# Own half steps for every tile of layer 0 under the softmax stage of a fused two-layer kernel

## The edit

The layer-0 work had one table for all engines: a starting half step for each kind of tile and, with few exceptions, one tile a step from there on; PE, ACT and DVE treated a tile in the same step or in the next. Now each engine has a table of its own, with a half step for every tile. The work, the ring and the waits stay as they were. The first query products share step 7 with the last key products, the keys' denominators go from step 9 to 8, the turns of the keys (e) from 10-13 to 11-14, the value products spread over steps 12 to 17, the y products go from 17/18 to 18/19, three of the turns of y stay in 22 and the fourth goes to 24, the film products (f) go from 23-26 to 25, 25, 25, 27, and all four turns of x1 go from 30/31 to 32, the last step. ACT's normalisation of y goes from 21 to 22, behind that step's exponentials. One reciprocal of the attention's row sums (INVERT) comes a step sooner.

```diff
         sc_bank, o_bank = bank[5:7], bank[7]
 
-        S_TURN_X, S_K, S_E, S_Q, S_V, S_TURN_Q, S_QSUM, S_ATT, S_Y, S_NORM_Y, S_TURN_Y, S_F, S_NORM_X1, S_TURN_X1 = (
-            0, 4, 10, 8, 12, 14, 12, 16, 17, 19, 22, 23, 27, 30)
+
+        PE_X, PE_K, PE_Q, PE_E, PE_V = (0, 1, 2, 2), (4, 5, 7, 7), (7, 7, 8, 9), (11, 12, 12, 14), (12, 14, 15, 17)
+        PE_TQ, PE_ATT, PE_Y, PE_TY, PE_F, PE_X1 = (16, 16, 17, 17), 17, (18, 18, 19, 19), (22, 22, 22, 24), (25, 25, 25, 27), (32, 32, 32, 32)
+        ACT_X, ACT_KEXP, ACT_QEXP, ACT_E = (0, 1, 2, 2), (4, 7, 7, 7), (8, 11, 13, 13), (11, 11, 11, 13)
+        ACT_TQ, ACT_VAR_Y, ACT_NORM_Y, ACT_TY, ACT_VAR_X1, ACT_NORM_X1, ACT_X1 = (16, 16, 17, 17), 20, 20, 22, 28, 30, (30, 32, 32, 32)
+        DVE_K, DVE_KSUM, DVE_Q, DVE_QSUM, DVE_V = (3, 4, 6, 6), 8, (8, 9, 10, 11), (13, 14, 16, 16), (13, 13, 16, 17)
+        DVE_ATT, DVE_Y, DVE_YSTAT, DVE_VAR_Y, DVE_INV_Y = 17, (18, 18, 19, 19), (18, 18, 19, 20), 20, 21
+        DVE_F, DVE_FSTAT, DVE_VAR_X1, DVE_INV_X1 = (23, 23, 25, 28), (27, 27, 27, 28), 28, 28
         SLOTS = 1 + H1 * TT
 
-        SCORE, INVERT = {0: 0, 1: 1, 3: 2, 5: 3}, {1: 0, 2: 1, 4: 2, 6: 3}
+        SCORE, INVERT = {0: 0, 1: 1, 3: 2, 5: 3}, {1: 0, 2: 1, 4: 2, 5: 3}
+
+        def at(table, g):
+            return [i for i, half_step in enumerate(table) if half_step == g]
 
         def l0_uses(n, g):
-            return ([((n, "x", g - S_TURN_X), "act")] * (S_TURN_X <= g < S_TURN_X + DC)
-                    + [((n, "e", g - S_E), "act")] * (S_E <= g < S_E + TT)
-                    + [((n, "k", g - S_K), "dve")] * (S_K <= g < S_K + DC)
-                    + [((n, "q", g - S_Q), "dve")] * (S_Q <= g < S_Q + TT)
-                    + [((n, "v", g - S_V), "dve")] * (S_V <= g < S_V + TT)
-                    + [((n, "tq", 2 * (g - S_TURN_Q) + i), "act") for i in range(2) if S_TURN_Q <= g < S_TURN_Q + DC // 2]
-                    + [((n, "att"), "dve")] * (g == S_ATT)
-                    + [((n, "y", 2 * (g - S_Y) + i), "dve") for i in range(2) if S_Y <= g < S_Y + TT // 2]
-                    + [((n, "ty", c), "act") for c in range(DC) if g == S_TURN_Y]
-                    + [((n, "f", g - S_F), "dve")] * (S_F <= g < S_F + TT)
-                    + [((n, "x1", 2 * (g - S_TURN_X1) + i), "act") for i in range(2) if S_TURN_X1 <= g < S_TURN_X1 + DC // 2])
+            return ([((n, "x", c), "act") for c in at(PE_X, g)] + [((n, "e", t), "act") for t in at(PE_E, g)]
+                    + [((n, "k", c), "dve") for c in at(PE_K, g)] + [((n, "q", t), "dve") for t in at(PE_Q, g)]
+                    + [((n, "v", t), "dve") for t in at(PE_V, g)] + [((n, "tq", c), "act") for c in at(PE_TQ, g)]
+                    + [((n, "att"), "dve")] * (g == PE_ATT) + [((n, "y", t), "dve") for t in at(PE_Y, g)]
+                    + [((n, "ty", c), "act") for c in at(PE_TY, g)] + [((n, "f", t), "dve") for t in at(PE_F, g)]
+                    + [((n, "x1", c), "act") for c in at(PE_X1, g)])
 
...
-                    if S_TURN_X <= g < S_TURN_X + DC:
-                        c = g - S_TURN_X
+                    for c in at(ACT_X, g):
                         from_ring(NT[:, c, :], ACT.Identity, n, "x", c, scale=col("L0_cond_norm_scale", c), bias=col("L0_cond_norm_bias", c))
-                    if S_K + 1 <= g < S_K + 1 + DC:
...
-                    if g == S_E - 1:
-
+                    if g == DVE_KSUM:
                         dve.wait_ge(kexp, n * DC + DC)
                         link0(nc.vector.scalar_tensor_tensor(out=kden[:], in0=nkmax[:], scalar=-MASKED / 2, in1=kden[:],
...
-                    if S_Y <= g < S_Y + TT // 2:
-
-                        if g == S_Y:
+                    for t in at(DVE_Y, g):
+                        if t == 0:
                             dve.wait_ge(qr_done, n * TT + TT)
-                        pair = range(2 * (g - S_Y), 2 * (g - S_Y) + 2)
-                        for t in pair:
-                            dve.wait_ge(r0.full, r0.at(n, "y", t))
-                            nc.vector.tensor_tensor(Q[:, t, :].rearrange("p (h d) -> p h d", d=DH0),
-                                                    r0.bank(n, "y", t)[:].rearrange("p (h d) -> p h d", d=DH0),
-                                                    qr[:, t, :].unsqueeze(2).to_broadcast([P, H0, DH0]), ALU.mult).then_inc(r0.emptied["dve"], 1)
-                        for t in pair:
-                            dve.wait_ge(*r0.done(n, "y", t))
-                            row_stats(Q, t)
-                    if g == S_NORM_Y:
+                        dve.wait_ge(r0.full, r0.at(n, "y", t))
+                        nc.vector.tensor_tensor(Q[:, t, :].rearrange("p (h d) -> p h d", d=DH0),
+                                                r0.bank(n, "y", t)[:].rearrange("p (h d) -> p h d", d=DH0),
+                                                qr[:, t, :].unsqueeze(2).to_broadcast([P, H0, DH0]), ALU.mult).then_inc(r0.emptied["dve"], 1)
+                    for t in at(DVE_YSTAT, g):
+                        dve.wait_ge(*r0.done(n, "y", t))
+                        row_stats(Q, t)
+                    if g == DVE_VAR_Y:
                         variance()
-                    if g == S_NORM_Y + 1:
+                    if g == DVE_INV_Y:
                         inv_std_end(n, 1)
...
-                    for s, i, w in ((S_Q, "q", "L0_cond_Wq"), (S_V, "v", "L0_cond_Wv")):
-
-                        if s <= g < s + TT:
-                            t = g - s
+                    for table, i, w in ((PE_Q, "q", "L0_cond_Wq"), (PE_V, "v", "L0_cond_Wv")):
+                        for t in at(table, g):
                             product(free(i, t), lambda k: NT[:, k, t * P:(t + 1) * P], lambda k: W[w][:, k, :]).then_inc(r0.full, 1)
-                    if S_TURN_Q <= g < S_TURN_Q + DC // 2:
-                        for c in range(2 * (g - S_TURN_Q), 2 * (g - S_TURN_Q) + 2):
-                            if c == 0:
-                                pe.wait_ge(qexp, n * TT + TT)
-                            turn(free("tq", c), Q, c).then_inc(r0.full, 1)
-                    if g == S_ATT:
-
+                    for c in at(PE_TQ, g):
+                        if c == 0:
+                            pe.wait_ge(qexp, n * TT + TT)
+                        turn(free("tq", c), Q, c).then_inc(r0.full, 1)
...
-                    if S_TURN_X1 <= g < S_TURN_X1 + DC // 2:
-
-                        if g == S_TURN_X1:
+                    for c in at(PE_X1, g):
+                        if c == 0:
                             pe.wait_ge(x1hat, n * TT + TT)
-                        for c in range(2 * (g - S_TURN_X1), 2 * (g - S_TURN_X1) + 2):
-                            turn(free("x1", c), H, c).then_inc(r0.full, 1)
+                        turn(free("x1", c), H, c).then_inc(r0.full, 1)
```

More of the change, by code:

```diff
@@ L475, in l0 @@
                 def l0(n, g):
-                    if S_TURN_X <= g < S_TURN_X + DC:
-                        c = g - S_TURN_X
+                    for c in at(ACT_X, g):
                         from_ring(NT[:, c, :], ACT.Identity, n, "x", c, scale=col("L0_cond_norm_scale", c), bias=col("L0_cond_norm_bias", c))
-                    if S_K + 1 <= g < S_K + 1 + DC:
-                        c = g - (S_K + 1)
+                    for c in at(ACT_KEXP, g):
                         act.wait_ge(kmax, n * DC + c + 1)
@@ L483, in l0 @@
                                              accum_out=kden[:, c:c + 1]).then_inc(kexp, 1)
-                    if S_Q + 1 <= g < S_Q + 1 + TT:
-                        t = g - S_Q - 1
+                    for t in at(ACT_QEXP, g):
                         act.wait_ge(qsub, n * TT + t + 1)
                         nc.scalar.activation(Q[:, t, :], Q[:, t, :], ACT.Exp).then_inc(qexp, 1)
-                    if S_E <= g < S_E + TT:
-                        t = g - S_E
+                    for t in at(ACT_E, g):
                         if t == 0:
@@ L492, in l0 @@
                         from_ring(H[:, t, :], ACT.Identity, n, "e", t, scale=cur[:, VALID + t:VALID + t + 1])
-                    if S_TURN_Q <= g < S_TURN_Q + DC // 2:
-                        for c in range(2 * (g - S_TURN_Q), 2 * (g - S_TURN_Q) + 2):
-                            from_ring(QT[:, c, :], ACT.Identity, n, "tq", c)
-                    if g == S_NORM_Y + 1:
+                    for c in at(ACT_TQ, g):
+                        from_ring(QT[:, c, :], ACT.Identity, n, "tq", c)
+                    if g == ACT_VAR_Y:
                         inv_std(n, 1)
-                    if g == S_NORM_Y + 2:
+                    if g == ACT_NORM_Y:
                         norm(n, 1, Q, yhat)
-                    if g == S_TURN_Y:
+                    if g == ACT_TY:
                         for c in range(DC):
@@ L503, in l0 @@
                         act.preload_act_table_set(EXP_AND_LN)
-                    if g == S_NORM_X1 + 1:
+                    if g == ACT_VAR_X1:
                         inv_std(n, 2)
```

(95 more changed lines are left out.)

## The computation

```python
def _L0_cond_ref(x, emb, src_mask, ...):              # 16 heads of 32
    xn = _layernorm(x, norm_scale, norm_bias)
    q, k, v = xn @ Wq + bq, xn @ Wk + bk, xn @ Wv + bv
    k = jnp.where(mask, -jnp.inf, k); v = jnp.where(mask, 0.0, v)
    q = jax.nn.softmax(q, axis=-1)                    # within a head
    k = jax.nn.softmax(k, axis=2)                     # over the sequence
    attn = jnp.einsum('bhse,bhsd->bhed', k, v)
    y = jnp.einsum('bhtd,bhed->bhte', q, attn)
    h = _layernorm(y, ...) * (1.0 + scale[:, None, :]) + shift[:, None, :]
    return x + jax.nn.silu(h) @ film_out_W + film_out_b

def _attention(xm, Wqkv, bqkv, Wproj, bproj):         # 8 heads of 64
    ...
    att = jax.nn.softmax(jnp.einsum('bhqd,bhkd->bhqk', q * hd ** (-0.5), k), axis=-1)
    out = jnp.einsum('bhqk,bhkd->bhqd', att, v)
```

## Baseline

| what | us |
|---|---|
| median of three runs | 4013.51 (4012.85 to 4014.08) |
| profiled execution | 4014.97, span 4013.2 |
| PE (TensorE) busy over the span | 3408.5 (85%) |
| DVE (VectorE) / ACT (ScalarE) / POOL (GpSimd) busy | 2704.5 / 2030.8 / 1894.0 |
| PE busy from 400 to 1300 us, a stretch wholly in `attend` | 836.7 of 900 (sum of nine windows of 100 us) |

### Profiler output for the unedited kernel

How to read it: one execution, slowest core, us unless ns; L and a number is a source line. 1 busy time by engine, 2 the same in 40 slices (tenths; PEclk the granted TensorE clock), 3 DMA queues, 4 the chain that set the end, 5 groups by cost and what they waited for, 6 DMA issues and landing times.

```text
span 4013.2 us, 36362 instructions
## 1 busy us (share of the span) xinstructions
PE 3408.5 (85%) x12362; PEld 1798.9 (45%) x12362; DVE 2704.5 (67%) x3459; ACT 2030.8 (51%) x3486; POOL 1894.0 (47%) x1139
## 2 busy tenths in 40 slices
PE   5798999999999997768888878888888888888858
PEld 1444444444444443344454444444544444544543
DVE  1343435343443433499899899898897997998992
ACT  1233333333333333656656656756755766666542
POOL 0021212222121212486667667767756766766760
PEclk8899999999999999858899898898898898888859
DMA  5001010101001010111222122122222122121111
GB/s 202 34 1 45 0 45 1 45 1 45 18 27 45 0 74 31 35 34 64 74 84 79 63 90 85 58 93 78 76 103 69 64 98 71 63 92 61 43 61 42
DMA packets 100937, 230.04 MB, mean 57 GB/s; under 512 B 10305, under 2 KB 10417, under 8 KB 97682
## 3 DMA queue, kind: packets, MB, share of 16 engines
q1 hardware_dynamic: 97186, 220.50, 16.3%
q10 hardware_dynamic: 3568, 7.21, 0.5%
HBM read 193.85 MB, written 33.83 MB: 57 GB/s over the span
## 4 chain that ended last, share of the span: by engine, by line
PE 18%; POOL 14%; DVE 13%; issue 13%; ACT 3%; DMA 0%; POOLq 0%; SPq 0%; DVEq 0%; ACTq 0%
POOL HS L1172 11%; PE bank L1533 10%; DVE HS L1411 6%; DVE acc L1416 5%; PE bank L1609 4%; PE bank L1550 3%; PE bank L1607 1%; POOL delta L1187 1%; POOL ZS L1178 1%; DVE U L1448 1%; POOL DU L1190 1%; ACT bank L1249 1%; POOL comb L1203 1%; PE bank L1559 0%; POOL comb L1206 0%
## 5 line engine op out<-in xcount | busy, mean ns | idle before, releaser
L1172 POOL TENSOR_TENSOR HS<-DU,brep 128x1024 f32<-128x1024 f32 x512 | 1196.8, 2356 | 635.4 <-PE bank L1550 635.4
L1411 DVE TENSOR_TENSOR_SCAN HS<-bank,HS 128x1024 f32<-128x1024 f32 x512 | 1168.4, 2282 | 70.5 <-ACT bank L1249 57.8
L1550 PE MATMUL bank<-ident,HS 128*128 128x128 f32 x4096 | 687.0, 319 | 339.1 <-DVE acc L1416 304.1
L1249 ACT ACTIVATE bank<-delta,aneg 128x511 f32<-128x511 f32 x1024 | 662.1, 680 | 500.6 <-DVE HS L1411 498.1
L1550 PEld LDWEIGHTS bank<-ident,HS 128*128 128x128 f32 x4096 | 558.8, 164 | 614.5 <-DVE HS L1411 397.8
L442 POOL TENSOR_TENSOR PR<-PR,rrec 128x512 f32<-128x512 f32 x256 | 260.0, 1039 | 1181.2 <-DVE rrec L704 1181.2
L1416 DVE SCALAR_TENSOR_TENSOR acc<-bank,C,acc 128x512 f32<-128x512 f32 x960 | 667.5, 738 | 134.0 <-PE bank L1550 132.5
L1533 PE MATMUL bank<-XM,w_l 128*128 128x512 f32 x1024 | 500.6, 636 | 43.8 <-DVE U L1448 19.1
L1533 PE MATMUL bank<-w_l,G 128*128 128x512 f32 x1024 | 474.4, 609 | 7.3 <-ACT delta L1259 3.9
L525 ACT ACTIVATE PR<-bank,nsmax 128x512 f32<-128x512 f32 x256 | 173.5, 682 | 381.4 <-DVE nsmax L700 380.7
L770 PE MATMUL bank<-w_l,NT 128*128 128x512 f32 x768 | 360.6, 615 | 4.7 <-ACT NT L473 4.5
(11 more groups left out here) (169 smaller groups left out, 3870.5 us busy)
## 6 DMA issues: line engine op xcount, KB each, us to landing
brep<-b_d SPq DMA_DIRECT2D x256, 256.0 KB, 3.2
w_l<-in_L_cond_W_in SPq DMA_DIRECT2D x14, 2048.0 KB, 9.6
w_l<-in_L_cond_W_full SPq DMA_DIRECT2D x8, 2048.0 KB, 8.5
w_l<-in_L_cond_W_out SPq DMA_DIRECT2D x7, 2048.0 KB, 9.2
X<-in_x SPq DMA_DIRECT2D x8, 1024.0 KB, 5.2
x_d<-X SPq DMA_DIRECT2D x8, 1024.0 KB, 4.7
xm_d<-XM SPq DMA_DIRECT2D x8, 1024.0 KB, 4.2
ot_d<-OT SPq DMA_DIRECT2D x8, 1024.0 KB, 4.1
```

The source lines that it names most:

```text
L1172: nc.gpsimd.tensor_tensor(HS[:, u % DEEP], DU[:, chunks(j, s), :], brep[:, m % 3, :].unsqueeze(1).to_broadcast([P, UC, T]), ALU.mult).then ...
L1249: last = nc.scalar.activation(dA[:, s, i, 1:T], delta[:, c, 1:T], ACT.Exp, scale=aneg[:, c, n:n + 1])
L1411: nc.vector.tensor_tensor_scan(h, dA[:, u % 2].rearrange("p i t -> p (i t)"), h, 0.0, ALU.mult, ALU.add).then_inc(scanned, 1)
L1550: last = nc.tensor.transpose(y_bank[t % 2][:, i * P:(i + 1) * P], h, ident[:])
```

## A guess before measuring

PE was taken to set the time, with only its waits able to go: 4013.5 less 31 us over seven elements, plus 7 for new waits, less 2 for the element alone, gives 3987.5; expected 3988 us, range 3962 to 4012.

## Timing with the edit

New time over old: 0.9868, so faster.

| | before | after |
|---|---|---|
| median | 4013.8 us (4012.85 to 4015.64) | 3960.89 us (3960.40 to 3962.71) |
| ratio | | 0.9868 (95% interval 0.9851 to 0.9886) |
| span of the profiled execution | 4013.2 us | 3960.8 us |
| PE busy over the span | 3408.5 us | 3387.0 us |
| stage behind, last 2443 us of the span: PE / DVE busy | 2009.2 / 2085.5 us | 2007.4 / 2085.3 us |

The change is 1.3% faster: 52.9 us, twice the 26 us that were forecast. It comes from the stage that the diff touches, whose last weighted sums end at 1576.65 us before and at 1523.94 after; the Mamba stage, the last 2443 us, shows nearly the same busy times. PE executes the same 12362 matmuls, yet is busy for 21.5 us less: some of its work ran slower before. The other 30.9 of the 52.4 us that the span lost are idle time of PE.

A forecast was written before the change was run, and what follows sets the result against it.

The forecast's parts named there:

- the three places: PE waits at the scaled keys, between y and first film products, and before the next element's products: 4.4 us an element gained.
- The step that failed: Where the change acts, PE sets the time, busy nine tenths of the stage; its work stays, only waits can go.
- The wait for the scaled keys: Before the first key turn: keys scaled a half step sooner, turned one later, so 1.57 us an element goes.
- gains 2: The element that runs alone, without another's attention woven in, was to get 2 us shorter, once.
- From the y products to the film products: End of y products to first film product: waits fall from 5.85 to 4.5 us, 1.3 us an element gained.
- The turns of x1: Last film product to next element: attention work fills the 3.28 us x1hat wait, bare evictions remain; 1.5 us gained.
- New waits at half steps without a product: Half steps left without a product take back perhaps 1 us in each woven element, 7 us in all.
- The strongest way to the other side: Scores wait for exponentials at two more places, x1 evictions fully exposed: 2.5 + 3 us lost, about 4022 us; slower 0.12.

## Looking back

### Why the forecast was too small

The forecast was 26 us of gain (3988 us, lower end of the range 3962), from waits of TensorE in three places: 1.6, 1.3 and 1.5 us in each of seven woven elements (layer 0 of one batch element under the attention of the one before), less 1 us each for new waits, plus 2 us in the element that runs alone. Measured were 52.9 us (4013.8 to 3960.9). The direction and the three places were right.

The step that failed is the premise that TensorE's work stays the same and only its waits can go. The work stayed, but not its time. In the seven woven elements the same 4369 matmul records took 19.5 us less after the change (1189.1 to 1169.6 us busy), as the mean granted clock rose from 0.97 to 0.99; the forecast had put this term at nothing. The idle time fell by 27.4 us, near the 24 that the forecast made of waits (31 less 7).

The main cause of the measured outcome: the new order puts attention work, film products and query products into the places where TensorE waited for ScalarE or VectorE. This shortens the waits, and the granted clock falls less often behind them: its mean over an element was 0.96 to 0.98 before and is 0.98 to 1.00 after. Undoing the tables of the early part (x, keys, queries, values) gave back 18.5 us, undoing those of the late part (film products, fourth turn of y, turns of x1) 36.8 us; together they are the whole gain.

- **The wait for the scaled keys (forecast 1.6 us an element).** Right in the woven elements, 1.5 us. In the element that runs alone "gains 2" was too small: the same wait was 4.23 us there, and the product behind it took 5.86 us at a clock of 0.62 in place of 3.6. The first woven element started 8.0 us earlier after the change, and with the early part undone alone 6.8 us of that were lost again.
- **From the y products to the film products (forecast 1.3 us).** The forecast let the wait of 2.31 us at the scores go because ScalarE's normalisation of y now stood behind the exponentials. It does not: it moved a step sooner, and before the change it began only after that wait had ended. VectorE had held the scores up, with its statistics of y ahead of their row maxima; some of these statistics now follow, and 1.03 us of the wait is left. The waits of this stretch fell from 5.85 to 5.04 us, with 4.5 forecast. That the sum came near was luck: the fill ahead of the film product was better than forecast (0.43 us of wait in place of 1.5), the scores worse. What was left out is the clock. Before, a wait of 2.38 us on the way was followed by a lower clock (0.64 and 0.79), and the first film product took 5.40 us. After, the film products take 3.5 us each. The late part without the turns of x1 was worth 23 us, 3.3 an element.
- **The turns of x1 (forecast 1.5 us).** The waits of this stretch fell from 3.46 to 1.97 us, as forecast; the rest is clock, since the turns behind the old wait ran slow (0.69, then 0.81). With these turns alone put back the kernel took 3974.7 us, 13.8 more, 2.0 an element. The wait was 2.88 us again, and the clock 0.57 behind it.
- **New waits at half steps without a product (forecast 7 us lost).** They did not come. In the element that was read, the waits of the three places fell by 1.57, 0.81 and 1.49 us, 27 us over seven; that is all the idle time that went. The short waits of steps 2 and 4 (1.23 and 0.36 us) are the same as before. The strongest way to the other side, more score waits and bare evictions of x1, did not come either: the next products wait 0.83 us for the last eviction. (By its own terms that way came to 4021 us, not 4022.)
- **The last attention, without layer 0,** was not in the forecast. It took 2.1 us longer: the clock fell behind two waits of 1.73 us that had been there before without a fall.

That the clock is a cost of its own, and not a side of the waits, was shown by adding work. Idle matmuls in two of the waits of the kernel before, with the chains through the other engines left as they were, made it 13.2 us faster (ratio 0.9968, 0.9955 to 0.9981): the first film product fell from 5.40 to 3.70 us and the period by 2.4 us. Stores that ran beside the slow turns of x1 are not the cause: with the clock held at 1.00 these turns ran at full rate at a DMA share of 0.64.

It does not always cost what the clock reads. In the kernel after, the fall that is left in the element shown is 1.7 us by the windows (0.58 for 3 us, 0.85 for 3 us). With that wait filled, 0.6 us came back in that element, since the Silu of ScalarE then became the last to end; the whole kernel gained 3.4 us. The Trainium skill ("TensorE: Matmul & The Clock Gate", section "Terms") prices a throttled time by its length times the missing share of the clock. The trace agrees where TensorE had the work to do next, about 1.7 us at the film product (5.40 against 3.70), and disagrees here, where 0.6 of 1.7 us came back.

In sum, four things were left out or mis-sized in the forecast: 19.5 us of work at a lower clock in the seven woven elements, 3.4 us of idle time (27.4 against 24), 6 us up to the end of the element alone (8.0 against 2), and 2.1 us lost in the last attention. These are 26.8 us, against 27 that were missing. How much of the 19.5 us waits would have covered is not shown for the changed kernel itself; in the kernel before, idle matmuls at two of the places made the seven elements 16.2 us shorter.

### What to carry to other kernels

Read the length of the instruction behind a wait as well as the wait: if it is longer than its kind is elsewhere and PEclk is below 1 there, the wait costs more than its idle time, as long as the same engine has the next work to do. Read it in every repetition, since the same wait may or may not be followed by a lower clock. Work whose inputs are ready long before, as attention turns, weighted sums or the next projections, is best placed as the cover of a chain through two other engines (statistics, normalisation, turn), and not spread evenly; here that order gave the gain. A schedule that runs once without the second layer woven in has its own waits, and they must be read from its own stretch. Before a wait is put down to a move of the diff, read on the engines behind it which instruction came late.

### What the hardware showed

Filling a wait with matmuls whose results nobody reads made a kernel faster: 4000.55 against 4013.72 us. Where the filler itself waited for a bank (2.80 us), it ran at the low clock (3.43 us for two, against 1.88 for the pair that followed work at once) and delayed the scores behind it. Half rate showed as PEclk 0.50 in a window of pure work, which is the 1.2 GHz level, and full rate as 1.00.

The length of a wait alone did not decide whether the clock fell behind it. After the change, the three turns of y behind the same wait of 3.58 us took 1.53 us in two elements and 2.45 to 2.82 in five; behind the wait of 1.73 us in the last attention the scores took 1.13 us in the kernel before and 1.45 and 1.58 in the kernel after.
